# Preparation of the first attention moved into its main block: load order, first statistics, folded value weights

**Profile.** One profiled execution on the slowest core, in us unless ns is written; L12 is line 12 of the kernel. 1 busy time (PEld: TensorE's weight loads), 2 busy tenths in 40 slices (PEclk: granted clock), 3 DMA queues, 4 the chain that ended last, 5 costly groups with the idle time before them and its releaser, 6 DMA issues. The chain is left out here.

```text
span 1687.6 us, 26835 instructions
## 1 busy us (share of the span) xinstructions
PE 1597.0 (95%) x10027; PEld 1423.4 (84%) x10027; DVE 1264.5 (75%) x1657; ACT 1024.5 (61%) x1620; POOL 794.0 (47%) x413
## 2 busy tenths in 40 slices
PE   5999999999999699999899999999999999689998
PEld 4889998999899687887699999999998999668887
DVE  3889998998998457776767887788777878466552
ACT  5787877788776424323677777777777776341110
POOL 2354445445444200000678888888887887600000
PEclk9999999999999899999999999999999999899999
DMA  8333233232323414331455677576666665704332
GB/s 307 84 81 87 63 88 100 64 82 78 93 64 89 124 37 125 99 99 50 107 125 138 141 144 147 146 141 141 138 155 135 147 148 128 212 13 112 94 93 75
DMA packets 146789, 189.71 MB, mean 112 GB/s; under 512 B 23408, under 2 KB 114672, under 8 KB 146672
## 3 DMA queue, kind: packets, MB, share of 16 engines
q1 hardware_dynamic: 146672, 188.17, 44.6%
HBM read 64.31 MB, written 8.45 MB: 43 GB/s over the span
## 5 line engine op out<-in xcount | busy, mean ns | idle before, releaser
L1305 POOL TENSOR_TENSOR x_pt_l<-x_pt_land,x_pt_h 128x1024 fp32r<-128x1024 f32 x128 | 305.0, 2404 | 122.5 <-ACT x_pt_h L1485 122.5
L1369 PE MATMUL acc<-x_pt_h,x_v_l 128*128 128x256 f32 x1024 | 291.4, 285 | 0.0
L1369 PE MATMUL acc<-x_pt_h,x_v_h 128*128 128x256 f32 x1024 | 290.7, 284 | 0.3 <-POOL x_pt_l L1305 0.3
L1369 PE MATMUL acc<-x_pt_l,x_v_h 128*128 128x256 f32 x1024 | 290.5, 284 | 0.0
L321 POOL TENSOR_TENSOR a_qs<-a_qs,a_qrec 128x1024 f32<-128x1024 f32 x64 | 121.9, 1905 | 285.8 <-DVE a_qrec L607 285.8
L1369 PEld LDWEIGHTS acc<-x_pt_h,x_v_h 128*128 128x128 f32 x1024 | 193.9, 189 | 3.2 <-POOL x_pt_l L1305 0.5
L1369 PEld LDWEIGHTS acc<-x_pt_l,x_v_h 128*128 128x128 f32 x1024 | 193.4, 189 | 2.6
L1369 PEld LDWEIGHTS acc<-x_pt_h,x_v_l 128*128 128x128 f32 x1024 | 193.7, 189 | 0.0
L1485 ACT ACTIVATE x_pt_h<-x_pt_land 128x1024 fp32r<-128x1024 f32 x128 | 128.3, 1050 | 82.0 <-PE acc L1369 59.6
L1564 DVE TENSOR_REDUCE x_smax<-work 128x1 f32<-128x1024 f32 x128 | 153.6, 1219 | 16.0 <-PE work L41 12.1
L1570 DVE STREAM_TRANSPOSE x_p<-x_p 128x1024 f32<-128x1024 f32 x128 | 156.5, 1237 | 9.8 <-ACT x_p L1478 2.6
(11 more groups left out here) (273 smaller groups left out, 4228.5 us busy)
## 6 DMA issues: line engine op xcount, KB each, us to landing
x_pt_land<-x_p SPq DMA_DIRECT2D x256, 256.0 KB, 4.9
a_qt<-a_qb SPq DMA_DIRECT2D x256, 128.0 KB, 2.7
f_lands<-f_blocks SPq DMA_DIRECT2D x112, 128.0 KB, 2.7
stage<-in_ctx SPq DMA_DIRECT2D x17, 512.0 KB, 4.1
X<-in_x SPq DMA_DIRECT2D x16, 512.0 KB, 12.7
w_rows<-in_L_ffn_W SPq DMA_DIRECT2D x16, 512.0 KB, 7.3
x_kn_f<-in_ctx SPq DMA_DIRECT2D x16, 512.0 KB, 6.1
x_rcp_all<-sums SPq DMA_DIRECT2D x64, 128.0 KB, 3.8
```

What stands on the lines that cost most here:

```text
L1305: pool.tensor_tensor(pt_l[h % 3][:, t], pt_land[h % 3][:, t], f32(pt_h[h % 2][:, t]), ALU.subtract).then_inc(S["pt_tail"], 1)
L1369: mm = pe.matmul(out, w[:, k, e, :], moving(x, k), start=k == 0 and e == 0 and n == 0, stop=k == NT - 1 and e == 1 and n == 2)
```

**Old kernel.**

- median of 3 runs: 1692.29 us
- profiled execution's own time: 1689.45 us
- its span in the profile: 1687.6 us
- busy: PE, weight load, DVE: 1597.0 us (95%), 1423.4 us (84%), 1264.5 us (75%)
- busy: ACT, POOL: 1024.5 us (61%), 794.0 us (47%)
- busy tenths of PE, first four of 40 slices: 5, 9, 9, 9
- GB/s moved, first four slices: 307, 84, 81, 87

**Task.**

```python
def _L0_xattn_ref(q, k, v, Wq, Wk, Wv, Wo, bo, g):   # q = layernorm(x), k = v = ctx_4096
    qh = einsum('bcn,oc->bon', q, Wq).reshape(b, HEADS, DIM_HEAD, -1)
    kh = einsum('bcn,oc->bon', k, Wk).reshape(b, HEADS, DIM_HEAD, -1)
    vh = einsum('bcn,oc->bon', v, Wv).reshape(b, HEADS, DIM_HEAD, -1)
    qh = softmax(qh, axis=-2) * SCALE
    kh = softmax(kh, axis=-1)
    context = einsum('bhdn,bhen->bhde', kh, vh)
    out = einsum('bhde,bhdn->bhen', context, qh).reshape(b, HIDDEN, -1)
    out = einsum('bcn,oc->bon', out, Wo) + bo[None, :, None]
    norm = maximum(sqrt(sum(out * out, axis=1, keepdims=True)), 1e-12)
    return out / norm * g * sqrt(DIM)

x = x + tanh(g_xattn[0]) * _L0_xattn_ref(layernorm(x), ctx_4096, ctx_4096, ...)
x = x + tanh(g_ffn[0]) * _L0_ffn_ref(layernorm(x), ...)
x = x + tanh(g_xattn[1]) * _L1_xattn_ref(...)
x = x + tanh(g_ffn[1]) * _L1_ffn_ref(...)
```

**Change tried.** The preparation block is gone and its work is placed in the engines' programs of the main block. Loads are issued as X(0), `Wq`, context(0), `Wk`, `Wo`, `Wv`, X(1), small ones, X(2), and X(3) to X(15) two per batch; the LoRA weights are issued in batch 7, the second attention's in batch 8. The mean and variance of batch 0 come from VectorE's bn_stats and bn_aggr; those of batch 1 are taken on ScalarE behind the first query exponential. ScalarE starts with a square root on a constant. `Wo` is turned in step 0 of batch 0 and folded with `Wv` in step 1, by way of `acc_ps` in place of `work_ps[1]`. The first tails are taken on VectorE, not on GpSimd. The raw weights lie over `ke` and `qb1`.

```diff
@@ -106,7 +106,7 @@
 
 
 
-        first_junk, eps = over(nc, "a_first_junk", [P, N], F32, env["stage_at"] + 28 * N), sb("eps", [P, 1])
+        eps = sb("eps", [P, 1])
         ins = sb("ins", [P, 2, 6])
 
         def row_sums(act, b, junk):
@@ -116,7 +116,7 @@
             wait(act, S["xn_done"], b - 1)
             wait(act, S["in_shift"], b - 1)
             act.activation(junk, X[:, b, :], ACT.Copy, accum_out=st[:, 0:1]).then_inc(S["in_sum"], 1)
-            act.wait_ge(S["in_sum"], b + 1)
+            act.wait_ge(S["in_sum"], b)
             act.activation(st[:, 1:2], st[:, 0:1], ACT.Copy, scale=-1.0 / N).then_inc(S["in_mean"], 1)
             act.wait_ge(S["in_mean"], b + 1)
             act.activation(junk, X[:, b, :], ACT.Square, bias=st[:, 1:2], accum_out=st[:, 2:3]).then_inc(
@@ -127,7 +127,8 @@
                 act.wait_ge(S["eps_set"], 1)
             act.wait_ge(S["in_square"], b + 1)
             st = ins[:, b % 2]
-            act.activation(st[:, 3:4], st[:, 2:3], ACT.Sqrt, bias=eps[:], scale=1.0 / N).then_inc(S["in_root"], 1)
+            act.activation(st[:, 3:4], st[:, 2:3], ACT.Sqrt, bias=eps[:], scale=1.0 / N if b else 1.0).then_inc(
+                S["in_root"], 1)
 
         def row_scale(dve, b):
             st = ins[:, b % 2]
@@ -137,6 +138,17 @@
             dve.scalar_tensor_tensor(st[:, 5:6], st[:, 1:2], 1.0, st[:, 4:5], ALU.mult, ALU.mult).then_inc(
                 S["in_shift"], 1)
 
+        def first_stats(dve):
+
+            st, six = ins[:, 0], env["stats"][:]
+            dve.wait_ge(x_loaded[0], 16)
+            for h in range(2):
+                dve.bn_stats(six[:, 6 * h:6 * h + 6], X[:, 0, 512 * h:512 * h + 512]).then_inc(first_sums, 1)
+            dve.wait_ge(first_sums, 2)
+            dve.bn_aggr(st[:, 1:3], six).then_inc(S["in_square"], 1)
+            dve.wait_ge(S["in_square"], 1)
+            dve.tensor_scalar(st[:, 1:2], st[:, 1:2], -1.0, None, ALU.mult).then_inc(S["in_mean"], 1)
+
         def norm_x(act, b):
             st = ins[:, b % 2]
             act.wait_ge(S["in_shift"], b + 1)
@@ -144,110 +156,18 @@
             act.activation(xn[:], X[:, b, :], ACT.Identity, bias=st[:, 5:6], scale=st[:, 4:5]).then_inc(S["xn_done"], 1)
 
 
-        with ExitStack() as w:
...
-            @block.scalar
-            def _(act):
-
-                act.wait_ge(turned, 1)
-                act.activation(wq[0][:], work_ps[0][:, 0], ACT.Copy).then_inc(head_done, 1)
-                act.wait_ge(turned, 2)
-                act.activation(paired_rows(wk[0][:]), block_rows(work_ps[0][:, 1]), ACT.Copy).then_inc(head_done, 1)
-                row_sums(act, 0, first_junk[:])
-                row_root(act, 0)
-                act.wait_ge(b_done, 1)
-                act.activation(by_parity(bvo[:]), b_rows, ACT.Copy).then_inc(head_done, 1)
-                row_sums(act, 1, first_junk[:])
-                row_root(act, 1)
-                norm_x(act, 0)
-                act.wait_ge(g_loaded, 32)
-
-                act.activation(tg[:, 4:8], tg[:, 0:4], ACT.Tanh).then_inc(gates_done, 1)
-                act.activation(env["warm"][:], ident[:, 0:1], ACT.Exp).then_inc(S["warmed"], 1)
...
+        wsem = lambda n: sem("w_" + n)
+        q_loaded, k_loaded, v_loaded, o_loaded = (wsem(n + "_loaded") for n in "qkvo")
+        g_loaded, bias_loaded, ident_zero, ident_ready = (wsem(n) for n in (
+            "g_loaded", "bias_loaded", "ident_zero", "ident_ready"))
+        w_turned, head_done, tail_done, eps_root = (wsem(n) for n in ("turned", "head_done", "tail_done", "eps_root"))
+        o_copied, b_done, b_copied, gates_done, g_scaled, first_sums = (wsem(n) for n in (
+            "o_copied", "b_done", "b_copied", "gates_done", "g_scaled", "first_sums"))
+        by_parity = lambda t: t.rearrange("p (j i o) -> p i j o", i=2, o=P)
+        b_rows = acc_ps[:].rearrange("p i (j o) -> p i j o", o=P)
+
+        paired_rows = lambda t: t.rearrange("p (h i a) -> p h a i", a=2, i=32)
+        block_rows = lambda t: t.rearrange("p (h a i) -> p h a i", a=2, i=32)
 
         ct = sb("ct", [P, NT, P])
         qs, ke = sb("qs", [P, 2, 2, HID]), sb("ke", [P, 2, N])
@@ -257,6 +177,11 @@
 
         q_tile = [P, 4, HT, 4, 32]
         qb = [over(nc, "a_qb0", q_tile, F32, env["stage_at"] + 24 * N), sb("qb1", q_tile)]
+        early = lambda n, s, at: over(nc, "a_" + n, s, F32, at)
+        ke_at, qb1_at = nc.sbuf_base - 16 * N, nc.sbuf_base - 8 * N
+        q_raw, k_raw = early("q_raw", [P, HT, P], ke_at), early("k_raw", [P, HT, P], ke_at + 2 * N)
+        v_raw, o_raw = early("v_raw", [P, HT, P], qb1_at), early("o_raw", [P, HID], qb1_at + 2 * N)
+        o_turn = early("o_turn", [P, HT, P], qb1_at + 4 * N)
         qt = sb("qt", [P, 2, 4, HT, P])
         gt, mt = sb("gt", [P, HID]), sb("mt", [P, HT, P])
         kmax, ksum, krec = sb("kmax", [P, HT]), sb("ksum", [P, HT]), sb("krec", [P, HT])
@@ -283,19 +208,44 @@
                         sp.dma_start(qt[64 * s:64 * s + 64, half, g].rearrange("p j n -> p (j n)"),
                                      qb[half][32 * g:32 * g + 32, 2 * s:2 * s + 2].rearrange("p a j t n -> p (a j t n)")
                                      ).then_inc(q_landed[half], 16)
-            load_lora(sp, env, 0)
-            done = env["x_small_loaded"]
-            for n, name in enumerate(("Wq", "Wk", "Ws")):
-                sp.dma_start(env["x_raw"][:, n], env["L1_xattn_" + name]).then_inc(done, 16)
-            for n, name in enumerate(("bq", "bk")):
-                sp.dma_start(env["bq_bk"][:, n:n + 1], env["L1_xattn_" + name].unsqueeze(1)).then_inc(done, 16)
-            sp.dma_start(env["bs_row"][:], env["L1_xattn_bs_"].unsqueeze(0).broadcast_to([P, P])).then_inc(done, 16)
+
+            def load_x(b):
+                sp.dma_start(X[:, b, :], env["x_dram"][b]).then_inc(x_loaded[b], 16)
+
+            def load_second_weights():
+                done = env["x_small_loaded"]
+                for n, name in enumerate(("Wq", "Wk", "Ws")):
+                    sp.dma_start(env["x_raw"][:, n], env["L1_xattn_" + name]).then_inc(done, 16)
+                for n, name in enumerate(("bq", "bk")):
+                    sp.dma_start(env["bq_bk"][:, n:n + 1], env["L1_xattn_" + name].unsqueeze(1)).then_inc(done, 16)
+                sp.dma_start(env["bs_row"][:], env["L1_xattn_bs_"].unsqueeze(0).broadcast_to([P, P])).then_inc(
+                    done, 16)
+
+            load_x(0)
+            sp.dma_start(q_raw[:], env["L0_xattn_Wq"].rearrange("(j p) c -> p j c", p=P)).then_inc(q_loaded, 16)
+            sp.dma_start(cx[:], env["ctx_dram"][0]).then_inc(S["ctx_loaded"], 16)
+            sp.dma_start(k_raw[:], env["L0_xattn_Wk"].rearrange("(j p) c -> p j c", p=P)).then_inc(k_loaded, 16)
+            sp.dma_start(o_raw[:], env["L0_xattn_Wo"]).then_inc(o_loaded, 16)
+            sp.dma_start(v_raw[:], env["L0_xattn_Wv"].rearrange("(j p) c -> p j c", p=P)).then_inc(v_loaded, 16)
+            load_x(1)
+            sp.dma_start(tg[:, 0:2], env["g_xattn"].unsqueeze(0).broadcast_to([P, 2])).then_inc(g_loaded, 16)
+            sp.dma_start(tg[:, 2:4], env["g_ffn"].unsqueeze(0).broadcast_to([P, 2])).then_inc(g_loaded, 16)
+            sp.dma_start(bo_row[:], env["L0_xattn_bo"].unsqueeze(0).broadcast_to([P, P])).then_inc(bias_loaded, 16)
+            sp.dma_start(gate_g[:, 0:1], env["L0_xattn_g"].rearrange("a p b -> p (a b)")).then_inc(bias_loaded, 16)
+            load_x(2)
             for b in range(NB):
                 if b:
                     move_queries(b - 1, 1)
                 if b + 1 < NB:
                     load_ctx(b + 1)
                 move_queries(b, 0)
+                for later in (2 * b + 3, 2 * b + 4):
+                    if later < NB:
+                        load_x(later)
+                if b == 7:
+                    load_lora(sp, env, 0)
+                if b == 8:
+                    load_second_weights()
 
             sp.wait_ge(S["ctx_turned"], NB)
             sp.wait_ge(S["c_tail"], NB)
@@ -323,6 +273,7 @@
             def add_bias(b):
 
                 pool.wait_ge(S["m_diag"], 2 * b + 2)
+                pool.wait_ge(S["bo_scaled"], 1)
                 pool.tensor_tensor(mt[:], mt[:], bo_row[:].unsqueeze(1).broadcast_to([P, HT, P]), ALU.add).then_inc(
                     S["m_biased"], 1)
 
@@ -332,8 +283,14 @@
                 pool.tensor_tensor(ot2[:], ot[:], rn[:].unsqueeze(2).broadcast_to([P, NT, P]),
                                    ALU.mult).then_inc(S["o_scaled"], 1)
 
-            tail_of(0, xh, xn[:], "x")
-            tail_of(0, ch, cx[:], "c")
+            pool.memset(eps[:], LN_EPS).then_inc(S["eps_set"], 1)
+            pool.memset(ident[:], 0.0).then_inc(ident_zero, 1)
+            pool.wait_ge(ident_zero, 1)
+            pool.affine_select(out=ident[:], in_=ident[:], compare_op=ALU.not_equal, fill=1.0, base=0,
+                               pattern=[[-1, P]], channel_multiplier=1).then_inc(ident_ready, 1)
+
```

(101 more changed lines are left out.)

**Forecast.** Latency, not throughput, was taken to bound the kernel's start: PE was busy 7.5 of the first 24 us. A gain of 11 us less 3.3 given back makes 7.7 us, so 1684.5 us, range 1680 to 1690.

**After the run.** Change in run time: -0.48%.

| | before | after |
|---|---|---|
| median | 1690.87 us (17 runs, 1687.14 to 1696.92) | 1682.57 us (17 runs, 1675.64 to 1688.88) |
| ratio, 95% interval | | 0.9952 [0.9939, 0.9965] |
| span of the profiled execution | 1687.6 us | 1680.6 us |
| first query product starts | 23.61 us | 11.57 us |
| context copy of batch 1 starts | 59.29 us | 48.57 us |

What follows compares the result with a forecast made beforehand.

Steps and rivals of the forecast that it cites:

- gain ahead of the first product: Chain before batch 0's first query product: shortened by the change, product near 12.5 us, 11 us earlier.
- give-back in batch 0: Work moved into batch 0 behind the first query exponential: statistics, root and value copy cost 3.3 us there.
- the estimated 5.5: Start of the kernel: first activations, now loaded first, land at about 5.5 us, against 8.2 as third load.
- 0.7 for the value-weight copy: Batch 0: the value copy (1.0 us) falls where ScalarE had idled only 0.3, so 0.7 us is lost.
- The step that failed: Batch 0: VectorE waits for the second batch's root, its next maximum comes 3.1 us later, a later wait takes back 0.5.
- The way to the other side: Batch 7: LoRA loads hold SyncE's queue 10.2 us between query moves; 10 us come back, kernel ends at 1695 us.

**Why the prediction was right, and which step of it was wrong.**

**The main cause.** The kernel is faster because its first product starts 11.4 us sooner (means of two traces each), and the largest part of that is work taken out of the serial chain in front of it that batch 0 does not need: the second batch's statistics and root, the value-weight copy, the gates and the end of a block. In the first pair of traces this work stands for 5.9 of 12.0 us (3.9 between shift and scaled copy, 2.0 between copy and head); X(0) loaded first is 3.9, the statistics on VectorE 1.2, the shorter way from head to product 1.2. With only the statistics, root and gates of batch 1 put back ahead of the first product the ratio to before was 0.9987 [0.997, 1.0003] (1691.24 us), where the whole change has 0.9952 [0.9939, 0.9965]: of the gain of 0.48% there is 0.13% left. The context copy of batch 1 then started at 55.8 us, 6.2 behind the trace of the changed kernel whose matmuls started at the same spacing; that trace's whole lead over before is 9.0 (mean of two traces before: 58.6). How much of this is the work itself the run does not say alone: of the 7.8 us by which its first product came later, 3.4 were a wait for X(1), the seventh load to be issued, which the kernel before did not have. The value-weight copy (0.9 us) and the block's end (0.4 us of wait) were not put back; their sizes are read off the trace of before.

**The forecast total.** 7.7 us was forecast, 8.3 measured (5.9 to 10.3). The sum was a gain ahead of the first product less a give-back in batch 0, and both terms exist. That the total came so close is in part luck: the lead at batch 1, which the sum describes, is 9.5 us by the means of two traces each, and the give-back was put too high. It is luck too on which side of 0.5% the gain fell: I had put 0.55 on within and 0.41 on faster than that, and the measured 0.48% has an interval of 0.35 to 0.61%.

**The gain ahead of the first product.** Said: product near 12.5, 11 us earlier. Measured: 11.57 and 11.61 after, 23.61 and 22.34 before, so 11.4 us by the means. Two misses cancel in it: X(0) was in use at 4.34 us, not at the estimated 5.5, and before varied by 1.3 us in its start, of which I had seen the later one.

**What is given back in batch 0.** Said: 3.3 us, 2.6 of it for the statistics and root in step 0 and 0.7 for the value-weight copy. Measured: 1.9, in two pieces. From the first query exponential to the second key exponential it was 6.46 and 6.47 us in the two traces before, and again 6.46 with the statistics and gates put back ahead; it was 7.90 in both traces of the changed kernel. So the moved work of step 0 costs 1.43 us. In the trace of before the later end of that stretch is

```profile
37.69 1.11 ACT L500 ACTIVATE a_ke<-work,a_kmax 128x1024 f32<-128x1024 f32 x1
```

and its start the query exponential at 31.22. The next such stretch grew from 4.83 to 5.34 us (6.49 in the trace that met a low clock there, see below), 0.5 for the value-weight copy, also with the statistics and gates ahead (5.32). From there to batch 1 all traces agree (15.64 to 15.69). ScalarE had 14.6 us of waits from 24 to 60 us before (7.3 for the key maxima, 6.6 for the turned keys, 0.7 for the contexts) and has 6.3 from 11 to 49 us after: of the 6.7 us of ScalarE's time that was moved behind the first query exponential, 4.8 went into waits.

**The step that failed.** I let the moved work push the batch through VectorE's wait for the root of batch 1: it was to delay the second query maximum by 3.1 us and the batch by 2.6. The wait is there, 2.10 us, and the maximum does start later behind the exponential, 5.52 us from its start in place of 2.62, or 2.9. But the batch is hardly delayed by it. With the wait taken away, by moving scale and shift one step later, the second key exponential came only 0.27 us sooner behind the first query exponential (7.63 us in place of 7.90), and VectorE waited 1.58 us for the next exponential instead. The limit behind it is ScalarE's own queue, which in that run goes from the first query exponential to the second key exponential without a gap: sums, two table loads, root, tanh, key copy. It holds the other 1.16 of the 1.43 us. The gates in it (1.5 us: table load and tanh) had no term in the forecast. The term of 2.6 us was still too large, because that step had waits in it before that took up the rest: the second key maximum waited 0.82 us for its product, for which I had taken off 0.5, and ScalarE 4.48 us for the turned keys, for which I had nothing. One thing that this run leaves open: its timed ratio, 0.9917 [0.99, 0.9933] from four runs, is better than the whole change's by about 0.35%, which 0.27 us do not explain; its trace is of the slowest of the four.

**The load order and the statistics on VectorE.** I counted them inside the 11 us without a size each. With the old order of the first loads alone the first product came 2.8 us later and the first key exponential 2.9 (19.16 against 16.27, both traces with matmuls 0.23 us apart), but the timed ratio, 0.9948 [0.993, 0.9965], does not tell it from the whole change. With the statistics on ScalarE as well the product came 3.2 us later and the ratio was 0.9971 [0.9953, 0.9988], whose interval still touches the whole change's. The product was then at 14.73 us, 8.2 us ahead of before (mean 22.98) of the 11.4: the larger part needs neither the order nor the statistics on VectorE. The first tail on VectorE in place of GpSimd was not run alone; by the traces it is most of the 1.2 us by which the stretch from the head to the product became shorter. Nor was it run alone that X(3) to X(15) and the later layers' weights are issued later. It is not what brings X(0) early: with those loads held back but X(0) issued third it was in use at 7.92 and 7.53 us, against 8.21 and 6.93 before.

**The way to the other side.** The LoRA load was to hold SyncE's queue for 10.2 us between two moves of queries. It held it for 1.83 us and ended 2.5 us before the next move; the lead over before stayed at 10.7 to 10.8 us through batches 1 to 15 (first traces). The 10.2 us before were thus not its own. What stood in front of it there were fourteen 512 KB loads of `X`, whose issue had itself held the queue for 10.34 us; that these were the reason is my reading, and no run separates it.

**What looked like a loss.** The first pair of traces shows a lead of 10.7 us at the last update of the first feed-forward layer and only 7.0 us at the end. Second traces of both kernels put it down to variation: the same instructions took 730.3 and 734.1 us before, 733.9 and 729.6 after. By their means the lead is 9.6 us at that update and 9.95 at the end, so the traces show no loss behind it; the timed medians, from 17 runs each, say 8.3.

**One more source of spread.** TensorE's clock met the same instructions at different levels. The first matmuls of the two traces of the changed kernel start at 11.57 and 11.61 us and follow each other by 0.23 us in one, by 0.43 in the other:

```profile
11.90 0.39 PE L40 MATMUL work<-a_wq_l,stage 128*128 128x512 f32 x1
12.13 0.40 PE L41 MATMUL work<-a_wq_h,stage 128*128 128x512 f32 x1
```

```profile
12.21 0.63 PE L40 MATMUL work<-a_wq_l,stage 128*128 128x512 f32 x1
12.63 0.63 PE L41 MATMUL work<-a_wq_h,stage 128*128 128x512 f32 x1
```

512 columns in 0.43 us are the pace of 1.2 GHz, and 0.23 us is near that of 2.4 GHz; the transposes in front are the same. The first key exponential starts at 16.27 us in one and 18.40 in the other, 2.1 us apart. At batch 1 1.0 us of that is left, because the trace that started fast met the low clock in the third of batch 0's four steps (granted clock 0.58 from 28 to 32 us, against 1.00 in the other) and took 6.49 us for a stretch that is 5.34 in the other. Both traces before started 0.43 us apart. That is why the give-back above is taken behind the first key exponential: from product to batch 1 it was 35.7 and 35.5 us before and 37.0 and 37.9 after, whose means also differ by 1.9, but only because a fast start and the slow third step about cancel. The Trainium skill, "TensorE: Matmul & The Clock Gate", section "What's actually happening", says that the activity monitor runs free of the kernel's start, so the point of change varies between executions; the two traces agree with that, without proving it.

**What to carry to other kernels.**

At a kernel's start look for the chain to the first product of the busiest engine, and move off it everything that the first tile does not need, even where the engine that does it stays equally busy. Issue loads in the order of use, but then ask what the next in-order instruction on each engine waits for: a statistic of the second tile placed ahead cost more in waiting for its load (3.4 us) than in work (2.9). When an engine waits for another, take that wait away before calling it the cause. Measure what is given back between two events that the start-up clock does not reach, and take a second trace of both kernels before explaining a difference of a few microseconds in unchanged code.

**What the runs showed of the hardware.**

- The granted clock reads 1.00 from 11.5 to 14 us in both traces of the changed kernel, while one ran its matmuls at the pace of 1.2 GHz (0.43 us apart). Further on, where the clock reads 0.50 (18 to 20 us of the first trace), the spacing is the same 0.43. So in the first microseconds of these traces the spacing of the matmuls tells the clock, and the column does not.
- A switch of ScalarE's table cost 1.28 us and nothing beside it: sums end at 21.00 us, the load starts at 21.02 and the root at 22.32. The Trainium skill, "ScalarE: Activation LUTs", section "What ACT_TABLE_LOAD costs", states about 1283 ns for the load, with which the trace agrees, and a drain of about 1380 ns more, which does not appear here; the measurement decides.
- The table load of the first key exponential ran while ScalarE waited for the key maximum (12.64 to 13.92 us, with the exponential at 16.27): it was free there.
- The same program got X(0), its third load, at 8.21 us in one execution and at 6.93 in another. Issued first, X(0) was in use at 4.34 and 4.38 us in the two traces of the changed kernel, and at 4.44 with the statistics of batch 1 ahead.
